# Self-attention: weighted values one slot later than the transposes, selection products one slot later still, and a head's copy out of PSUM on ScalarE

### What is the reference?

```python
AC = jnp.einsum('bhid,bhjd->bhij', q + u_bias[None, :, None, :], k)
BD = jnp.einsum('bhid,hjd->bhij', q + v_bias[None, :, None, :], rp)
BD = _rel_shift(BD)
attn = jax.nn.softmax((AC + BD) * scale, axis=-1)
out = jnp.einsum('bhij,bhjd->bhid', attn, v)
```

### Which lines change?

The products with the values (`weighted`) and their copy (`partials`) move one slot later, and the joining matmul (`combine`) one slot later than that. Within a slot TensorE now runs transposes, combine, weighted, products; before it ran transposes, combine, products, weighted. `take` moves from VectorE to ScalarE, behind `partials`; its release of the PSUM tile is waited for by the next head's first `combine`. `values` moves behind `total` on VectorE.

```diff
         TURN = LAG + 2
-        SLOTS = NG + TURN + 2
+        WEIGH = TURN + 1
+        JOIN = TURN + 2
+        SLOTS = NG + JOIN + 1
...
                 def combine(g):
-                    it = g % TPB
+                    m, it = g // TPB, g % TPB
                     pe.wait_ge(s_pb, g + 1)
+                    if it == 0 and m > 0:
+                        pe.wait_ge(s_fin, m)
...
                 def weighted(g):
                     pe.wait_ge(s_pt, g * 2 + 2)
+                    if g >= 1:
+                        pe.wait_ge(s_pb, g)
                     if g % TPB == 0:
                         pe.wait_ge(s_vh, g // TPB + 1)
-                        if g > 0:
-                            pe.wait_ge(s_fin, g // TPB)
...
                     if valid(s - TURN):
                         transposes(s - TURN)
-                    if valid(s - TURN - 1):
-                        combine(s - TURN - 1)
+                    if valid(s - JOIN):
+                        combine(s - JOIN)
+                    if valid(s - WEIGH):
+                        weighted(s - WEIGH)
                     products(s, s - LAG)
-                    if valid(s - TURN):
-                        weighted(s - TURN)
...
+                def take(m):
+                    act.wait_ge(s_comb, m * TPB + TPB)
+                    if m > 0:
+                        act.wait_ge(s_fs, m * 3)
+                    nc.scalar.activation(on[:, :, :], po[:, P:P + TPB * VW].rearrange("p (i e) -> p i e", e=VW),
+                                         ACT.Copy).then_inc(s_fin, 1)
...
                     if valid(s):
                         keep_rows(s)
-                    if valid(s - TURN):
-                        partials(s - TURN)
+                    if valid(s - WEIGH):
+                        partials(s - WEIGH)
+                    if s >= JOIN + TPB - 1 and (s - JOIN) % TPB == TPB - 1:
+                        take((s - JOIN) // TPB)
...
-                def take(m):
-                    dve.wait_ge(s_comb, m * TPB + TPB)
-                    nc.vector.tensor_copy(on[:, :, :], po[:, P:P + TPB * VW].rearrange("p (i e) -> p i e", e=VW))\
-                      .then_inc(s_fin, 1)
...
-                for s in range(SLOTS):
-                    done = s - TURN - TPB
-                    if done >= 0 and done % TPB == 0:
-                        take(done // TPB)
+                for s in range(SLOTS + 1):
+                    done = s - JOIN - TPB
                     if valid(s - TURN):
-                        if (s - TURN) % TPB == 0:
-                            values((s - TURN) // TPB)
                         evacuate(s - TURN)
                     if valid(s - LAG):
                         total(s - LAG)
+                    if valid(s - TURN) and (s - TURN) % TPB == 0:
+                        values((s - TURN) // TPB)
                     if done >= 0 and done % TPB == 0:
                         finish(done // TPB)
```

### What did one profiled run look like?

How to read it: one execution, slowest core, us unless ns; L and a number is a source line. 1 busy time by engine, 2 the same in 40 slices (tenths; PEclk the granted TensorE clock), 3 DMA queues, 4 the chain that set the end, 5 groups by cost and what they waited for, 6 DMA issues and landing times. The chain is left out here.

```text
span 2458.3 us, 57165 instructions
## 1 busy us (share of the span) xinstructions
PE 2096.0 (85%) x20980; PEld 1656.8 (67%) x20980; DVE 1872.0 (76%) x3583; ACT 1589.2 (65%) x2307; POOL 502.0 (20%) x820
## 2 busy tenths in 40 slices
PE   6968888888888888888888888899668999779993
PEld 3646666666666666666766666677455777779993
DVE  5538888888888888888888888889777777464564
ACT  2447777777777777777777777778244666434551
POOL 1022111212111112121121111111102000655135
PEclk8969999999999999999999999999788999599996
DMA  7789999999999999999999999999103000315454
GB/s 268 280 286 385 396 393 397 389 394 395 396 395 378 391 391 387 397 389 385 389 390 391 393 396 397 392 387 398 35 15 160 2 0 0 91 67 177 140 155 142
DMA packets 233839, 713.57 MB, mean 290 GB/s; under 512 B 34427, under 2 KB 71791, under 8 KB 232559
## 3 DMA queue, kind: packets, MB, share of 16 engines
q1 hardware_dynamic: 207471, 649.25, 69.7%
q0 software_dynamic: 26112, 60.87, 7.4%
HBM read 345.61 MB, written 364.38 MB: 289 GB/s over the span
## 5 line engine op out<-in xcount | busy, mean ns | idle before, releaser
L576 ACT ACTIVATE ub<-pu 128x1152 f32<-128x1152 f32 x512 | 579.8, 1132 | 368.7 <-DMA ring<-ub 302.0
L609 DVE CUSTOM_DVE_ANT_0 sc<-pa,bd 128x1024 f32<-128x1024 f32 x512 | 625.5, 1222 | 172.1 <-PE pa L495 165.7
L602 DVE COPY pt<-pp 128x512 f32<-128x512 f32 x1024 | 660.0, 685 | 42.8 <-PE pp L533 26.8
L569 ACT ACTIVATE sc<-sc,mn 128x1024 f32<-128x1024 f32 x512 | 589.2, 1151 | 9.9 <-DVE mn L609 1.2
L533 PE MATMUL pp<-ident_sb,sc 128*128 128x128 f32 x4096 | 571.8, 284 | 0.9 <-ACT sc L569 0.9
L533 PEld LDWEIGHTS pp<-ident_sb,sc 128*128 128x128 f32 x4096 | 448.6, 143 | 104.8 <-issue 103.4
L491 PE MATMUL pu<-rp,qv 48*128 48x384 f32 (+2 forms) x1920 | 430.8, 342 | 22.5 <-DMA qv<-qsplit 11.4
L552 PE MATMUL po<-pt,vh 128*32 128x128 f32 x8192 | 334.2, 281 | 101.7 <-DVE pt L602 97.1
L495 PE MATMUL pa<-kk,qu 48*128 48x512 f32 x1024 | 378.0, 449 | 0.0
L552 PEld LDWEIGHTS po<-pt,vh 128*32 128x32 f32 x8192 | 194.5, 110 | 221.2 <-DVE pt L602 193.2
L491 PEld LDWEIGHTS pu<-rp,qv 48*128 48x128 f32 x1920 | 291.7, 189 | 41.3 <-ACT ub L576 13.5
(11 more groups left out here) (209 smaller groups left out, 2698.5 us busy)
## 6 DMA issues: line engine op xcount, KB each, us to landing
ring<-ub SPq DMA_DIRECT2D x512, 576.0 KB, 10.6
bd<-ring SPq DMA_DIRECT2D x512, 512.0 KB, 9.4
qsplit<-parts SPq DMA_DIRECT2D x48, 512.0 KB, 3.9
qv<-qsplit POOLq DMA_DIRECT2D x192, 64.0 KB, 5.7
kk<-qsplit POOLq DMA_DIRECT2D x192, 64.0 KB, 5.9
qu<-qsplit POOLq DMA_DIRECT2D x192, 64.0 KB, 5.5
xsort<-zeros SPq DMA_DIRECT2D x16, 624.0 KB, 6.9
sorted_x<-xsort SPq DMA_DIRECT2D x78, 128.0 KB, 2.5
```

Of the source, the lines that this page charges most:

```text
L569: nc.scalar.activation(sc[:, g % 4, :], sc[:, g % 4, :], ACT.Exp, scale=-1.0, bias=mn[:, g % 4:g % 4 + 1]).then_inc(s_exp, 1)
L576: nc.scalar.activation(ub[:, g % 4, :].rearrange("p (c n) -> p c n", c=3), pu[:, :, 0:UB], ACT.Copy).then_inc(s_ub, 1)
L602: nc.vector.tensor_copy(pt[:, g % 2, c * 512:(c + 1) * 512], pp[:, c, :]).then_inc(s_pt, 1)
L609: nc.vector.tensor_tensor_reduce(out=sc[:, g % 4, :], in0=pa[:, :], in1=bd[:, g % 4, :], scale=1.0, scalar=3e38, op0=ALU.add, op1=ALU.min, ...
```

### How long did it take before?

| what | value |
|---|---|
| time, median of 3 runs | 2464.99 us (2459.3 to 2468.24) |
| the profiled execution | 2460.11 us, span 2458.3 us |
| TensorE, VectorE, ScalarE busy over the span | 85%, 76%, 65% |
| exponentials (one a slot) between 500 and 1500 us | 325, so 3.08 us a slot |
| from 500 to 1000 us: TensorE, VectorE, ScalarE busy | 439.80, 422.84, 382.94 of 500 us |
| DMA in the same stretch | busy share 1.03, 391 GB/s, granted TensorE clock 0.99 |
| `take`, the copy of a finished head (line 622) on VectorE | 299 ns, after 34.2 us of idle time in all for 41 of them |
| `weighted` starts at 1003.26, 1007.01, 1010.12, 1012.73 and 1015.34 us | the one at 1007.01 begins a head |

### What was expected?

It took a 2.72 us loop between ScalarE and TensorE as the bound, growing to 3.29 us a slot. 2465 + 128 (64 heads, 2.0 us each) + 5 for DMA bursts = 2598 us, range 2560 to 2640 us.

### Did it help?

New time over old: 1.0127, so slower.

The changed kernel takes 2495.14 us (median of 4 runs, 2491.4 to 2497.59) against 2466.61 us before (4 runs, 2459.3 to 2469.61). The ratio is 1.0127, with a 95% interval of 1.0095 to 1.0159: 28.5 us slower. The span of the profiled execution is 2489.6 us, against 2458.3 us.

A forecast was written before the change was run, and what follows sets the result against it.

The forecast's parts named there:

- the values entering the ring: Values' matmuls, now between combine and products, add 0.57 us to the ScalarE-TensorE loop, giving 3.29 us in every slot.
- The length of that loop before, 2.72 us: ScalarE and TensorE waiting on each other, from one keep_rows to the next in an undisturbed slot: 2.72 us.
- DMA's pace before, and its slack after: DMA busy throughout, mean slot 3.08 us before; after the change most DMA waits vanish, 5 us allowed for bursts.
- The start of a head: A head's first two slots, 3.75 and 3.11 us, lose VectorE's delay; take on ScalarE adds about 0.30 us.
- The way to a faster end: Loop hides below DMA and head-start costs, 60 us come back: 2405 us; chance 0.06 of faster by over 0.3%.

### Why was the prediction right about the direction and wrong about the size?

The forecast was 2598 us (2560 to 2640) and slower; the measurement is 2495.14 us, slower by 28.5 us instead of 133.

**The main cause, the values entering the ring: right.** The forecast said that the values' matmuls, put between the joining matmul and the products, would lengthen the loop in which ScalarE's copy of the position products and of the partial sums, the joining matmul, and the products wait for one another, since the next joining matmul still needs the partial sums of the slot before. The trace shows the values in this loop for 0.57 us, with TensorE's weight load for the joining matmul waiting for ScalarE in 318 of 319 slots between 500 and 1500 us, and ScalarE for TensorE's products in 314. With only the values moved back behind the products, and the rest of the change kept, the kernel took 2456.69 us, 38 us less and 0.2% below the kernel before. With the matmuls made twice at that place it took 2713.34 us, 0.43 us a slot more for 0.44 us more work.

**The length of that loop before, 2.72 us: the step that failed.** The forecast took the distance of two of ScalarE's copies in an undisturbed slot for the loop's own work and set 2.72 + 0.57 = 3.29 us for every slot. But the products that such a copy waits for were done at 1003.33 us and the copy started at 1003.54 us, which is 10.69 us after the issue of the write that frees its buffer, that of four tiles earlier to the ring in HBM; the writes issued from 984 to 1000 us landed in 10.3 to 10.7 us. With the changed kernel as the measure, 0.22 us of the 2.72 were that wait. The idle time in front of the copy even named DMA, and the forecast kept it for the longer slots only. The loop's own work was about 2.50 us, and the changed kernel shows 3.07 us, up to 3.14 us in some slots. A head takes 24.97 us instead of 26.6, and 64 x 1.63 = 104 us is all of the error. That DMA stood in those slots is shown by the kernel before with half of each skewed read left out: its slots fell to 2.56 to 2.67 us, and its time from 2463 to 2317.53 us. In that kernel TensorE's own work fills the slot, so the 2.50 us are a difference of two readings and were not seen by themselves.

**DMA's pace before, and its slack after: right.** The mean slot of before, 3.07 us, was set by DMA, so most of the 0.57 us disappeared in waits that had been there: the loop rose from 2.50 to 3.07 us and more, and the slot only from 3.07 to 3.12. The forecast allowed 5 us for DMA's waits that stay; over the whole changed kernel ScalarE's copies of the products wait 5.5 us for DMA. With the half read the changed kernel took 2491.56 us, no less than the fastest of its runs with the full read, while the kernel before fell by 146 us. The place of the values alone costs 38 us with the full read, and 276 us with the half read, where DMA is not in the way. The whole change costs 28.5 us with the full read and 174 us with the half read, as its other parts save time.

The Trainium skill, in "Perfetto Trace Analysis", section "Identifying the Most-Contended Engine", advises judging DMA by its HBM utilization instead of its occupancy. The traces agree in part. Between the kernel before, held back by DMA, and the changed one with the values' matmuls made twice, which was not, the busy share read 1.03 and 0.99, but the rate 391 and 338 GB/s. Between the kernel before and the changed one neither tells much: 1.03 and 1.02, 391 and 383 GB/s. There the wait of ScalarE's copies for DMA tells it, 198.8 us before and 4.1 us after, from 500 to 1500 us.

**The start of a head: half right.** The forecast counted a gain from removing the stalls of a head's first two slots (1.4 us above the 2.72 us) and a cost of 0.30 us for the copy on ScalarE. In the changed kernel the next head's first joining matmul waits for that copy, and its slot takes 3.37 us against 3.07 to 3.14 for others, so the cost was sized well. The gain is real but hidden: with the values moved back, the head's stalls are gone and a head is only 0.13 us shorter, since DMA still needs its time. Where half of each skewed read is left out as well, the same kernel takes 2215.16 us, 102 us less than the kernel before with that half read, in which TensorE still stalls for 1.55 us a head.

**The way to a faster end** that the forecast named, a loop that hides below DMA's pace, failed by 0.05 us a slot: 3.12 against 3.07 us.

### What carries over to other kernels?

A distance between two starts in a quiet stretch is a loop's length only if none of its waits ends on something outside the loop; check a short idle time in front of the loop's member against the landing time of the DMA that frees its buffer. When work moves into a loop, its price is the new length of the loop less the pace that already held the slot, not the length of the work. To find out what sets that pace, take a part of the suspect's work away in both kernels, here a fifth of DMA's rate (383 to 300 GB/s in the changed kernel): the one that doesn't move is bound elsewhere.

### What did the runs show of the hardware?

- DMA's landing time fell faster than its load. In the changed kernel a ring write of 576 KB landed in 8.8 us at 383 GB/s, with the values' matmuls doubled in 7.2 us at 338 GB/s, and with the half read in 4.4 us at 300 GB/s; in the kernel before it took 10.6 us at 391 GB/s and set the pace. The busy share went only from 1.03 to 0.90. The rate alone does not give the landing time: in the kernel before with the half read it was 5.5 us, also at 338 GB/s.
- A second pass of the eight 128x128 matmuls on 32 columns, right behind the first, added 0.44 us to TensorE, where the first took 0.57 us up to the next work.
- The granted clock was 1.00 of 2.4 GHz from 500 to 1500 us in the changed kernel, with TensorE idle for 0.36 us in its slots, and 0.99 and 0.98 before; the forecast didn't need it, and it explains nothing of the loss.
